# A four-part transformer step on one core: constants of the first batch in groups on two queues, DVE's norm, products of zeros, zero fills at a later step

## The chip, the core and the metric

The program runs on one core of a Trainium2 chip. Five engines work on their own instruction streams and meet at semaphores: PE (TensorE, matrix products), DVE (VectorE), ACT (ScalarE), POOL (GpSimd) and SP, which here only issues DMA transfers. ACT and POOL can issue transfers too. The metric is the device time of one execution in microseconds; less is better.

## The reference, cut to what matters

```python
x = x + sampled_attention(ctx, ctx, layernorm(x), mask)   # L0: offsets from the query, two sampled keys each
x = x + experts0(layernorm(x))                            # 32 experts, 4 per token
x = x + cross_attention(layernorm(x), ctx, ctx)           # L1: 16 heads, layernorm of its own
x = x + experts1(layernorm(x))                            # 8 experts, 2 per token, 20 balancing rounds

# inside sampled_attention, per batch
K, V = ctx @ Wk.T + bk, ctx @ Wv.T + bv
Qp   = q @ Wq.T + bq
off  = Qp @ Woff.T + boff
loc  = mod(ref + off + arange(Q), (1 - mask).sum(-1) - 1)  # a place among the keys
i0   = floor(place(loc)); i1 = i0 + 1                      # values at i0 and i1 are blended
```

x is 4 x 512 x 128, the context 4 x 154 x 128.

## The kernel before, in words

**The prologue.** SP issues sixteen loads of constants and of batch 0's rows, all counted by the semaphore `consts_in` (L460 to L468), then nineteen late loads counted by `late_in` (L475). ACT, DVE, POOL and PE each wait for all sixteen before their first work on data. Each engine then runs a list of pieces for batch 0, written out by hand: `FIRST_DVE`, `FIRST_ACT`, `FIRST_PE`, `FIRST_POOL`. In order of the data: statistics of the rows on DVE (piece 0, L1164, L1167), reciprocal deviation on ACT (1, L827, L828), the normed rows `xn0` on ACT (2, L833, with a shift made by DVE, L1178), transposes on PE (3, L1901), copy `xnT` on ACT (L845), query projection on PE (4, L1906), copy `qT` on ACT (L848), offsets on PE (6, L1917), then `v`, wrapping and `vi` on DVE (7 and the pieces by name, L1208 to L1219), the index `ibf` on DVE and ACT (L1222, L854), and its store by SP (L498).

Beside it runs the table of keys and values: PE multiplies the context with `wkv` (L1927, the "tab1" and "tab0" halves), DVE adds biases and takes differences (L1233, L1235), POOL splits them into bf16 parts `T1` (L617 to L621), ACT scales one of these to `T2` (pieces 15 and 16, L861). DVE also counts the mask (piece 5, L1191 to L1197). `qhg` is the query in rows (PE L1912, DVE L1202), `dxT` the transposed fractions (PE L1936, ACT L866).

**The loop of 80 steps** (20 per batch). For step g, SP loads the indices spread over partitions into one of five slots of `oh` ("spread", L508 and L509), once the sample that used the slot five steps ago is done. DVE compares them with the partition number (`one_hot`, L1479, two steps ahead), PE multiplies with the tables (`sample`, L2048 and L2052), ACT, PE and DVE bring the samples into scores, POOL weighs values. Pieces for the next batch and routing pieces for the batch before are slotted into steps.

**Zero fills.** SP also writes zeros behind the routed rows of each of 32 experts (`fill_ends`, L491 and L494), two a step from step `FIRST_FILLS_STEP` = 66 on, the last six after the loop. Before the first, SP waits for `tables_made`: DVE makes `efilli` (L1283) in a routing piece of batch 1 that falls in step 64. The place of each fill is read into registers (L491), then a transfer is issued (L494). Tiles of part 1 are loaded after the fills and after the scatters of POOL.

**Unread products.** Between the balancing rounds of the last part PE multiplies two constants into a bank that nobody reads (`unread`, L2272).

Of the kernel before, what the change touches and what calls it, by code (L numbers as in the profile page):

```python
# [16 lines left out]
P = 128  # L17
# [44 lines left out]
FIRST_PE = ("tab1", 3, 4, 6, "tab0", 9, 16)  # L62
FIRST_ACT = (1, 2, 3, 4, 11, 15, 16, 17)
FIRST_DVE = (0, 2, 5, "tab1", 7, "turns", "wrap", "place", "fraction", "tab0", 9)
DVE_PREPS = {7: (), 8: (7,), 9: ("turns", "wrap"), 10: ("place", 9), 14: ("fraction",)}
# [19 lines left out]
TAIL_PAIRS = (32, 34, 36, 38)  # L85
FIRST_FILLS_STEP = 66
LAST_SCORES, LAST_SHARE, LAST_WEIGH, CTX_TURN, CTX_READ, CTX_OUT, X1_SUM, X1_DEV = 0, 1, 2, 3, 4, 5, 6, 7
# [15 lines left out]
LANES_MADE = 4  # L103
UNREAD_BANK = 3
UNREAD_ROUND, UNREAD_PICK, UNREAD_RANK, UNREAD_TABLE = 7, 20, 10, 10
GATHERED = [16 * K0 * B // 2] * QT + [0] * 2
# [43 lines left out]
LOAD_STEPS = [8 + 4 * n for n in range(EXPERT_LOADS)]  # L150
N_CONSTS, N_LATE = 16, 19
INDEX_STEP = 17
# [25 lines left out]
def seq_kernel(nc, a, out):  # L178
    ctx = ExitStack()
    with ctx:  # L180
# [169 lines left out]
        with ExitStack() as raw_ctx:  # L350
# [54 lines left out]

        names = """consts_in late_in experts0_in consts_made
            var0 rs0 shifts_ready xn0_ready bias_added tails prep_ps prep_read placed index_ready index_out tab_f tab_split tab_ready
# [10 lines left out]
            xg_ps xgh_ready xgl_ready gate_ps upp_ps sg1_ready h1_ready hT1_ps hT1_ready y1_ps yo_ready  # L418
            sk_row_in sk_row_exp sk_row_ln sk_part_max sk_col_max sk_col_spread sk_col_in sk_col_exp
            sk_part_sum sk_col_sum sk_col_ln sk_col_inv sk_ones""".split()  # L420
# [38 lines left out]
        def _(sp):  # L459
            sp.dma_start(XR[:, 0:QT], a["x"][0:1].rearrange("a (t p) d -> p (a t) d", p=P)).then_inc(s["consts_in"], 16)  # L460
            consts = [(ident[:], a["ident"]), (wq0[:], a["wq0"]), (bq0[:], a["bq0"]), (bcol[:], a["bcol"]), (cx[:], a["cx"]),
                      (mski[:], a["mask"]),
                      (woff[:], a["woff"]), (pcol[:], a["pcol"]), (jmask[:], a["jmask"]), (locrow[:], a["locrow"]),
                      (wkv[:], a["wkv"]), (bkv[:], a["bkv"]), (vrow[:], a["vrow"]), (vtail[:], a["vtail"]),
                      (bkvp[:], a["bkvp"])]
            assert len(consts) + 1 == N_CONSTS
            for dst_, src in consts:
                sp.dma_start(dst_, src).then_inc(s["consts_in"], 16)  # L468
            late = [(XR[:, QT:], a["x"][1:].rearrange("a (t p) d -> p (a t) d", p=P)), (irow[:], a["irow"]), (upper[:], a["upper"]), (bo[:], a["bo"]), (wo[:], a["wo"]), (gw0[:], a["gw0"]),
                    (eb0[:], a["eb0"]), (ebase[:], a["ebase"]), (efill[:], a["ebase"]), (vtailp[:], a["vtailp"]), (lower[:], a["lower"]),  # L470
# [41 lines left out]
            for g in range(ALL_STEPS):  # L512
                b, n = divmod(g, STEPS)
                if n == INDEX_STEP and b + 1 < B:
                    store_index(b + 1)
                spread(g)
                if g in LOAD_STEPS:
                    load_experts(LOAD_STEPS.index(g))
                if g >= FIRST_FILLS_STEP:
                    fill_ends(2 * (g - FIRST_FILLS_STEP), 2)  # L520
            for n in range(ALL_STEPS - FIRST_FILLS_STEP, E0 // 2):
                fill_ends(2 * n, 2)

# [64 lines left out]
        def _(pool):  # L588
            pool.memset(nil[:], 0.0).then_inc(s["consts_made"], 1)
            pool.memset(rmask[:, QT, :], 0.0).then_inc(s["consts_made"], 1)  # L590
            pool.wait_ge(s["consts_in"], 16 * N_CONSTS)
            c = Steps(pool, s["pool_step"])

            def prep(b, n):
                if n == 0:
                    for i in range(2):
                        if b:
                            pool.wait_ge(s["prep_ps"], prep_use(b - 1, "tab1") + 1)
                        src = cx[:, b, P + i:P + i + 32].unsqueeze(2).to_broadcast([D, 32, GH])
                        pool.tensor_copy(ctail[:, i, :].rearrange("p (r j) -> p r j", j=GH), src).then_inc(s["tails"], 1)  # L600
# [221 lines left out]
        def _(act):  # L822
# [13 lines left out]
            def prep(b, n):  # L836
                rows = XR[:, b * QT:(b + 1) * QT]
                if n == 1:
                    deviation(NA, "0", b + 1)
                if n == 2:  # L840
                    norm_apply(NA, rows, xn0, b, "xn0").then_inc(s["xn0_ready"], 1)
# [4 lines left out]
                if n == 4:  # L846
                    act.wait_ge(s["prep_ps"], prep_turn(b, "qT") + 1)
                    act.activation(qT[:], prep_bank(b, "qT"), ACT.Identity, bias=bcol[:, 0:1]).then_inc(s["prep_read"], 1)  # L848

# [7 lines left out]
                if n in T2_SLOTS:  # L857
                    act.wait_ge(s["tab_ready"], 2 * b + 1)
                    for j in T2_SLOTS[n]:
                        at = slice(32 * j, 32 * j + 32)  # L860
                        last = act.mul(T2[:, b % 2, :, :, at], T1[:, b % 2, :, 1, :].rearrange("p n (g r) -> p n g r", g=NG)[:, :, :, at],  # L861
                                       jmask[:, j:j + 1])
                    last.then_inc(s["t2_ready"], 1)
# [94 lines left out]
            def score_exponentials(q):  # L958
                act.wait_ge(s["sc_in"], q + 1)
                act.activation(ee[:], sc[:], ACT.Exp, scale=0.5 * INV_SQRT).then_inc(s["sc_exp"], 1)  # L960

            act.preload_act_table_set("natural_log_exp_and_others")
            act.wait_ge(s["consts_in"], 16 * N_CONSTS)
            for n in FIRST_ACT:
# [135 lines left out]
            for it in range(SINK):  # L1100
                if it in SHIFTED:
                    act.wait_ge(s["sk_row_in"], SHIFTED.index(it) + 1)
                    act.activation(sE[:], sR[:], ACT.Exp).then_inc(s["sk_row_exp"], 1)
                if it == 0:
                    act.wait_ge(s["sk_col_in"], 1)
                    act.activation(sG[:], sQ[:], ACT.Exp).then_inc(s["sk_col_exp"], 1)
                if it == SINK - 1:
                    act.wait_ge(s["sk_row_in"], len(SHIFTED) + 1)
                    act.activation(srow[:, 2, :], srow[:, 1, :], ACT.Ln).then_inc(s["sk_row_ln"], 1)
                if it + 1 == SINK or it + 1 in SHIFTED:  # L1110
# [5 lines left out]
            act.wait_ge(s["sk_row_in"], len(SHIFTED) + 2)  # L1116
            act.activation(sE[:], sR[:], ACT.Exp).then_inc(s["sk_row_exp"], 1)
            act.preload_act_table_set("silu_and_others")
# [39 lines left out]
        def _(dve):  # L1158
            dve.wait_ge(s["consts_in"], 16 * N_CONSTS)
            dve.wait_ge(s["consts_made"], 2)  # L1160
# [22 lines left out]
            def prep(b, n):  # L1183
                rows = XR[:, b * QT:(b + 1) * QT]
                length, minus_length, rlength = len3[:, b, 1:2], len3[:, b, 2:3], len3[:, b, 3:4]
                if n == 0:
                    if b == 1:
                        dve.wait_ge(s["late_in"], 16 * N_LATE)
                    norm_stats(c, NA, rows, "var0")
                if b == 0 and n == 5:  # L1190
                    c.tick(dve.tensor_tensor(offset[:], bcol[0:HK, 1:2], pcol[0:HK, 2:3], ALU.add))  # L1191
                    for i in range(B):
# [32 lines left out]
                for i, (at, use, ch) in enumerate(table_slots(b, 13, 15)):  # L1225
                    if n == at:
                        tabf = xnT[:] if b else first_tabs[0]
                        dve.wait_ge(s["prep_ps"], prep_turn(b, use) + 1)
                        if i:
                            dve.wait_ge(s["tab_split"], 2 * b + 1)  # L1230
# [504 lines left out]
            for it in range(SINK):  # L1735
                if it in SHIFTED:
# [8 lines left out]
                    if it == 0:  # L1745
                        dve.reduce_max(scol[:, 0, :], sR[:].rearrange("p t e -> p e t"), AX_X).then_inc(s["sk_part_max"], 1)
                        dve.wait_ge(s["columns_turned"], 3)
                        dve.reduce_max(smx[:], PS[0:E1, 0, 0:P], AX_X).then_inc(s["sk_col_max"], 1)
                    dve.wait_ge(s["sk_row_exp"], SHIFTED.index(it) + 1)
                c.link(dve.reduce_sum(rowsum, sE[:], AX_X))  # L1750
# [23 lines left out]

            dve.wait_ge(s["sk_row_ln"], 1)
            c.link(dve.tensor_tensor(sQ[:], sR[:], over_experts(srow[:, 2, :]), ALU.subtract))
# [3 lines left out]
            c.link(dve.tensor_scalar(keepm[:], sR[:], EXP_FLOOR, None, ALU.is_ge))  # L1780
            dve.wait_ge(s["sk_row_exp"], len(SHIFTED) + 1)
            c.link(dve.tensor_tensor(sE[:], sE[:], keepm[:], ALU.mult))
# [105 lines left out]
        def _(pe):  # L1888
            pe.wait_ge(s["consts_in"], 16 * N_CONSTS)

# [4 lines left out]
            def prep(b, n):  # L1895
# [7 lines left out]
                if n == 4:  # L1903
                    prep_free(b, "qT")
                    bank = prep_bank(b, "qT")
                    pe.matmul(bank, wq0[:], xnT[:], start=True, stop=True).then_inc(s["prep_ps"], 1)  # L1906
                if n == 9:
# [10 lines left out]
                for at, use, ch in table_slots(b, 12, 14):  # L1918
                    if n == at:
                        prep_free(b, use)  # L1920
                        bank = prep_bank(b, use)
                        if ch:
                            pe.wait_ge(s["tails"], 2 * b + 2)
# [132 lines left out]
            def turn_samples(m):  # L2056
# [5 lines left out]
                last.then_inc(s["pt_ps"], 1)  # L2062

            for n in FIRST_PE:
                prep(0, n)
            pe.wait_ge(s["prep_read"], prep_use(0, "dxT") + 1)
            for g in steps():
# [391 lines left out]
```

## Time and profile before

| | |
|---|---|
| median of 3 runs | 816.29 us (810.79 to 819.57) |
| profiled execution | 817.03 us |
| its span, first to last instruction | 815.0 us |
| mean granted TensorE clock | 0.931 |
| busy shares of the span | PE 78%, DVE 68%, POOL 51%, ACT 44% |
| chain of waits by engine | PE 38%, DVE 31%, POOL 8%, issue 7%, DMA 6%, SP's queue 5%, ACT 4% |

Times in the profile are microseconds from the span's start. A row of a timeline gives start and length, engine, line, operation, output and input, how often it is merged (x4), and in brackets how long the engine was idle before and what ended that. "SPq" is SP's queue of DMA issues. The chain of waits goes back from the last instruction to what released it at each step. A granted clock of 1.00 is what the throttle allows; whether the engine runs at 1.2 or 2.4 GHz is seen in the length of equal products.

### The profile page before, as it was taken

To read this page: it belongs to the slowest core of one execution; us is meant where nothing else is said; L and a number is where in the kernel's file an instruction comes from. 1 tells how busy PE (TensorE), PEld (TensorE's weight loads), DVE (VectorE), ACT (ScalarE), POOL (GpSimd) and SP (SyncE) were. 2 spreads that over 40 slices of the span, in tenths; PEclk is the share of its full clock that TensorE was granted. 3 is DMA by queue.
4 is the path that set the end of the run, shared out by engine and by line. 5 is a ranking of instruction groups with operands and counts; after the bars stand their busy time and mean duration, and the time that the engine had idled before them with its cause. 6 is when DMAs were issued, how large, how long until landed. Compare 5 with 4: busy or idle time off the path is not lost.

```text
span 815.0 us, 14482 instructions
## 1 busy us (share of the span) xinstructions
PE 639.6 (78%) x4300; PEld 418.3 (51%) x4328; DVE 557.8 (68%) x1533; ACT 357.5 (44%) x829; POOL 411.8 (51%) x436
## 2 busy tenths in 40 slices
PE   3699789887757677898987787778737767999990
PEld 1244345334323377887975444435323325888880
DVE  2569879899768786778856676867457776444443
ACT  2245435435413458777753444444421012555552
POOL 2316737579738663554535686775300004766741
PEclk9999999999989889999998999999959997999995
DMA  6699998677559485465647011100030000111216
GB/s 173 193 340 321 334 301 274 210 251 233 159 163 305 125 239 142 145 208 147 190 127 264 25 29 30 35 1 14 13 116 2 1 0 27 49 47 46 50 30 164
DMA packets 129332, 112.55 MB, mean 138 GB/s; under 512 B 12197, under 2 KB 122282, under 8 KB 128874
## 3 DMA queue, kind: packets, MB, share of 16 engines
q1 hardware_dynamic: 102570, 86.58, 34.2%
q0 software_dynamic: 7168, 15.61, 6.6%
q10 hardware_dynamic: 19520, 9.44, 4.1%
q8 instruction: 38, 0.62, 0.3%
q14 instruction: 36, 0.29, 0.1%
HBM read 84.19 MB, written 24.77 MB: 134 GB/s over the span
## 4 chain that ended last, share of the span: by engine, by line
PE 38%; DVE 31%; POOL 8%; issue 7%; DMA 6%; SPq 5%; ACT 4%; DVEq 1%; ACTq 0%; POOLq 0%
PE PS L2359 4%; DVE NMp L1578 4%; PE PS L2164 4%; PE PS L2335 3%; PE PS L2340 3%; DMA oh<-index 3%; DVE oh L1479 3%; PE PS L2177 3%; PE PS L2350 2%; PE PS L2234 2%; PE PS L2236 2%; PE PS L2148 2%; POOL vv L655 2%; PE PS L2132 1%; DVE pkr L1418 1%
## 5 line engine op out<-in xcount | busy, mean ns | idle before, releaser
L1479 DVE TENSOR_SCALAR oh<-oh,pcol 128x2560 bf16<-128x2560 bf16 x80 | 79.7, 997 | 32.1 <-DMA oh<-index 30.5
L660 POOL DMA_INDIRECT xs<-xn,row x64 | 70.7, 1104 | 47.6 <-DVE row L1339 20.0
L712 POOL DMA_INDIRECT yb<-ys,yrow x64 | 62.4, 975 | 58.9 <-PE PS L2164 22.2
L803 POOL DMA_INDIRECT xg<-xrows,tok x39 | 37.5, 961 | 100.0 <-DVE tok L1837 88.4
L2061 PE MATMUL PS<-ident,gs 128*128 128x128 f32 x320 | 53.4, 291 | 33.0 <-ACT vv L979 32.6
L979 ACT COPY vv<-PS 128x256 f32<-128x256 f32 x80 | 31.2, 390 | 90.9 <-DVE pk L1514 89.2
L2061 PEld LDWEIGHTS PS<-ident,gs 128*128 128x128 f32 x320 | 34.7, 144 | 69.7 <-issue 69.0
L2164 PE MATMUL PS<-xT,wgu 128*96 128x128 f32 x512 | 70.3, 283 | 0.0
L2052 PE MATMUL PS<-oh,T 128*32 128x512 bf16 x960 | 69.9, 399 | 0.3
L2048 PE MATMUL PS<-oh,T 128*128 128x512 bf16 x212 | 62.2, 397 | 9.2 <-DVE oh L1479 7.2
L971 ACT COPY gs<-PS 128x512 f32<-128x512 f32 x80 | 46.6, 582 | 49.0 <-PE PS L2052 48.5
L2164 PEld LDWEIGHTS PS<-xT,wgu 128*96 128x96 f32 x512 | 63.3, 172 | 0.0
L1578 DVE TENSOR_REDUCE NMp<-PS 128x4 f32<-128x616 f32 x64 | 49.1, 795 | 8.5 <-PE PS L2132 7.7
L2177 PE MATMUL PS<-wd,h 96*128 x256 | 43.0, 292 | 14.4 <-DVE h L1627 12.3
L808 POOL DMA_INDIRECT zrows<-yo,dst x39 | 38.6, 990 | 29.7 <-DVE yo L1868 26.4
L655 POOL TENSOR_TENSOR vv<-vv,coef 128x640 f32<-128x640 f32 x30 | 44.5, 1487 | 15.8 <-DVE oh L1479 15.1
L1863 DVE TENSOR_TENSOR h<-sg,PS 128x512 f32<-128x512 f32 x39 | 26.9, 689 | 33.8 <-PE PS L2340 32.6
L2272 PE MATMUL PS<-upperb,irowb 128*128 128x512 bf16 x173 | 45.1, 408 | 0.0
L2177 PEld LDWEIGHTS PS<-wd,h 96*128 96x128 f32 x256 | 35.0, 198 | 19.1 <-issue 18.4
L2052 PEld LDWEIGHTS PS<-oh,T 128*32 128x32 bf16 x960 | 18.6, 97 | 45.8 <-issue 37.7
L2359 PE MATMUL PS<-wd,hT 128*128 x312 | 41.4, 276 | 0.7 <-DVE yo L1868 0.6
L1493 DVE COPY wgu<-w 128x192 f32 x128 | 30.9, 281 | 12.1 <-issue 5.0
(410 smaller groups left out, 1568.2 us busy)
## 6 DMA issues: line engine op xcount, KB each, us to landing
oh<-index SPq DMA_DIRECT2D x80, 512.0 KB, 4.1
oh<-index SPq DMA_DIRECT2D x80, 128.0 KB, 5.4
x<-xs SPq DMA_DIRECT2D x128, 64.0 KB
ys<-y ACTq DMA_DIRECT2D x64, 128.0 KB
w<-in_w SPq DMA_DIRECT2D x8, 384.0 KB, 5.4
xs<-nil SPq DMA_DIRECT2D x7, 320.0 KB
xs<-nil SPq DMA_DIRECT2D x32, 64.0 KB
wg1r<-in_wg SPq DMA_DIRECT2D x1, 2048.0 KB, 8.4
```

Source lines behind the costliest of these rows:

```text
L655: pool.tensor_tensor(v, v, w, ALU.mult).then_inc(s["vw_ready"], 1)
L660: pool.indirect_dma_start(xs[:], bass.IndirectOffsetOnAxis(ap=row0[:, QT * b + t, k:k + 1], axis=0), xn1[:, b % 2, t, :], None).then_inc(s ...
L712: pool.indirect_dma_start(yb[:, b % 2, t, k, :], None, ys[b // 2][:], bass.IndirectOffsetOnAxis(ap=yrow0[:, QT * b + t, k:k + 1], axis=0))\
L971: act.copy(gs[:, g % 2, :], PS[:, 5 + g % 2, :]).then_inc(s["g_ev"], 1)
L1479: dve.tensor_scalar(rows, rows, pcol[:, 0:1], None, ALU.is_equal).then_inc(s["oh_main"], 1)
L1578: dve.reduce_max(nm[:, t, :, MAX_COLUMN], src, AX_X).then_inc(s["mx_used"], 1)
L2048: pe.matmul(o, T2[:, b % 2, p, n // NK, :], oh[:, slot, GH, :], start=(p == 0), stop=False, skip_group_check=True)
L2052: last = pe.matmul(o[32 * j:32 * j + 32, :], T1[:, b % 2, p, 0, 32 * h:32 * h + 32], oh[:, slot, j, :], start=False, stop=(p == 2), skip_g ...
L2061: last = pe.transpose(PS[:, PT_BANK[m % len(PT_BANK)], t * P:(t + 1) * P], gs[:, m % 2, t * P:(t + 1) * P], ident[:])
L2164: last = pe.matmul(PS[0:I0, GU_BANKS[m % 2], (2 * v + i) * P:(2 * v + i + 1) * P], wgu0[:, m % WBUFS, i, v * I0:(v + 1) * I0], xT0[:, m % ...
L2177: last = pe.matmul(PS[:, ROWS_BANK, i * P:(i + 1) * P], h0[:, u % 2, i * P:(i + 1) * P], wd0[:, bass.ds(expert[2 * u + i] * D, D)], start= ...
L2359: last = pe.matmul(PS[:, 7, 0:P], hT1[:, n % 2, j * P:(j + 1) * P], wd[:, bass.ds(cols[n], P)], start=(j == 0), stop=(j == CHUNKS - 1))
```

## The change

- `consts_in` becomes three semaphores. `rows_in` counts batch 0's rows, `pcol` and `ident`, issued first by SP. `queries_in` counts nine: six more from SP and `bkvp`, `vrow`, `jmask` from ACT's queue. `keys_in` counts four from ACT's queue: batch 0's context, `wkv`, `bkv`, `vtail`. ACT issues the four before its table load and the three behind it. The context of the other batches becomes the first late load; POOL waits for the late loads before it copies batch 1's tails.
- Waits: DVE and ACT begin on `rows_in`, POOL on `keys_in`, PE on the memset of `nil`. DVE waits for `queries_in` before its tables and before the mask, PE before the query projection and the second table, ACT before `qT` and `T2`; PE waits for `keys_in` before the first table.
- Batch 0's normed rows are made by DVE (`rows`: subtract the mean, multiply), not by ACT. DVE's order becomes statistics, rows, shift, first table, mask; ACT makes T2 (15, 16) before the index (11).
- PE multiplies zeros (bf16, 128 x 512, into bank 6, unread): 14 before its first piece, 2 after the transposes, 2 after the query projection, 8 after `qhg`, 22 after `dxT`.
- Zero fills begin at step 69, three a step; none is left after the loop.
- In the balancing rounds two of ACT's semaphores are joined in one, with the counts of the waits adjusted.

```diff
-FIRST_ACT = (1, 2, 3, 4, 11, 15, 16, 17)
-FIRST_DVE = (0, 2, 5, "tab1", 7, "turns", "wrap", "place", "fraction", "tab0", 9)
+FIRST_ACT = (1, 3, 4, 15, 16, 11, 17)
+FIRST_DVE = (0, "rows", 2, "tab1", 5, 7, "turns", "wrap", "place", "fraction", "tab0", 9)
-FIRST_FILLS_STEP = 66
+FIRST_FILLS_STEP, STEP_FILLS = 69, 3
+UNREAD_START, UNREAD_BETWEEN = 14, {3: 2, 4: 2, 9: 8, 16: 22}
-N_CONSTS, N_LATE = 16, 19
+N_ROWS, N_QUERIES, N_KEYS, N_LATE = 3, 9, 4, 20
...
         def _(sp):
-            sp.dma_start(XR[:, 0:QT], ...).then_inc(s["consts_in"], 16)
-            consts = [(ident[:], a["ident"]), (wq0[:], a["wq0"]), (bq0[:], a["bq0"]), (bcol[:], a["bcol"]), (cx[:], a["cx"]),
-                      (mski[:], a["mask"]),
-                      (woff[:], a["woff"]), (pcol[:], a["pcol"]), (jmask[:], a["jmask"]), (locrow[:], a["locrow"]),
-                      (wkv[:], a["wkv"]), (bkv[:], a["bkv"]), (vrow[:], a["vrow"]), (vtail[:], a["vtail"]),
-                      (bkvp[:], a["bkvp"])]
+            sp.dma_start(XR[:, 0:QT], ...).then_inc(s["rows_in"], 16)
+            sp.dma_start(pcol[:], a["pcol"]).then_inc(s["rows_in"], 16)
+            sp.dma_start(ident[:], a["ident"]).then_inc(s["rows_in"], 16)
+            queries = [(wq0[:], a["wq0"]), (bcol[:], a["bcol"]), (mski[:], a["mask"]), (woff[:], a["woff"]), (locrow[:], a["locrow"]),
+                       (bq0[:], a["bq0"])]
+            for dst_, src in queries:
+                sp.dma_start(dst_, src).then_inc(s["queries_in"], 16)
-            late = [(XR[:, QT:], ...
+            late = [(cx[:, 1:], a["cx"][:, 1:]), (XR[:, QT:], ...
...
                 if g >= FIRST_FILLS_STEP:
-                    fill_ends(2 * (g - FIRST_FILLS_STEP), 2)
-            for n in range(ALL_STEPS - FIRST_FILLS_STEP, E0 // 2):
-                fill_ends(2 * n, 2)
+                    first = STEP_FILLS * (g - FIRST_FILLS_STEP)
+                    fill_ends(first, min(STEP_FILLS, E0 - first))
...
         def _(pool):
-            pool.wait_ge(s["consts_in"], 16 * N_CONSTS)
+            pool.wait_ge(s["keys_in"], 16 * N_KEYS)
...
         def _(act):
-                if n == 2:
+                if n == 2 and b:
                     norm_apply(NA, rows, xn0, b, "xn0").then_inc(s["xn0_ready"], 1)
...
+            for dst_, src in ((cx[:, 0:1], a["cx"][:, 0:1]), (wkv[:], a["wkv"]), (bkv[:], a["bkv"]), (vtail[:], a["vtail"])):
+                act.dma_start(dst_, src).then_inc(s["keys_in"], 16)
             act.preload_act_table_set("natural_log_exp_and_others")
-            act.wait_ge(s["consts_in"], 16 * N_CONSTS)
+            for dst_, src in ((bkvp[:], a["bkvp"]), (vrow[:], a["vrow"]), (jmask[:], a["jmask"])):
+                act.dma_start(dst_, src).then_inc(s["queries_in"], 16)
+            act.wait_ge(s["rows_in"], 16 * N_ROWS)
...
         def _(dve):
-            dve.wait_ge(s["consts_in"], 16 * N_CONSTS)
+            dve.wait_ge(s["rows_in"], 16 * N_ROWS)
...
+                if n == "rows":
+                    norm_apply(NA, rows, xn0, "0", b + 1).then_inc(s["xn0_ready"], 1)
                 if b == 0 and n == 5:
+                    dve.wait_ge(s["queries_in"], 16 * N_QUERIES)
...
         def _(pe):
-            pe.wait_ge(s["consts_in"], 16 * N_CONSTS)
+            pe.wait_ge(s["consts_made"], 1)
+            def unread_zeros(n):
+                zeros = nil[:].bitcast(BF16)[:, 0:P]
+                for _ in range(n):
+                    pe.matmul(PS[:, 6, :].rearrange("p (a c) -> p a c", a=QT), zeros, zeros.unsqueeze(1).to_broadcast([P, QT, P]),
+                              start=True, stop=True)
...
+            unread_zeros(UNREAD_START)
             for n in FIRST_PE:
+                if n == 3:
+                    pe.wait_ge(s["rows_in"], 16 * N_ROWS)
                 prep(0, n)
+                unread_zeros(UNREAD_BETWEEN.get(n, 0))
```

## Rows read from the trace of the kernel before

**Rows 1.** Chain of waits, first 40 us: start us, length us, engine and line
```profile
0.75 0.44 SPq L460
...
7.47 2.80 DMA bkvp<-in_bkvp
...
11.00 2.04 PE PS L1927 x4
...
14.19 1.09 PE PS L1901 x4
...
15.94 2.09 PE PS L1906 x2
...
18.79 2.01 PE PS L1917 x2
...
20.92 0.76 DVE v L1208
...
25.68 1.95 DMA index<-ibf
...
32.89 0.90 DVE oh L1479
...
33.93 1.44 PE PS L2048 x3
```

**Rows 2.** Timeline of the start, all engines: start, length, instruction, idle before
```profile
0.75 1.28 ACT L962 ACT_TABLE_LOAD   x1 [0.75 <-PEq L2451]
...
10.30 0.87 DVE L1164 BATCH_NORM_STATS2 sta<-XR 128x6 f32<-128x128 f32 x4 [10.30 <-DMA bkvp<-in_bkvp]
...
12.25 0.16 DVE L1178 SCALAR_TENSOR_TENSOR shifta<-mva,rstda 128x4 f32<-128x4 f32 x1 [0.67 <-ACT rstda L828]
12.33 0.15 DVE L1191 TENSOR_TENSOR offset<-bcol,pcol 80x1 f32<-80x1 f32 x1
...
15.23 0.39 DVE L1233 TENSOR_TENSOR vv<-PS,bkvp 128x256 f32<-128x256 f32 x1
...
18.74 1.15 POOL L621 TENSOR_TENSOR T<-vv,T 128x512 bf16<-128x512 f32 x1
...
25.50 2.12 ACT L861 ACTIVATE T<-T,jmask 128x384 bf16<-128x384 bf16 x4
```

**Rows 3.** Timeline of TensorE, batch 1's transposes and query projection inside the loop
```profile
43.35 0.63 PE L1901 MATMUL PS<-ident,xn 128*128 128x128 f32 x4 [0.21 <-ACT xn L833]
...
45.81 1.02 PE L1906 MATMUL PS<-xnT,wq 128*128 128x512 f32 x2
```

**Rows 4.** Windows: stretch, length, busy of five engines, granted clock, DMA share, GB/s
```profile
0.00:10.30 10.30, 0.00 (x0) 0.00 (x0) 0.00 (x1) 1.28 (x1) 0.47 (x6) 1.00 0.64 174
10.30:16.00 5.70, 4.33 (x11) 2.44 (x11) 4.65 (x23) 2.73 (x7) 0.52 (x2) 1.00 0.93 264
```

**Rows 5.** Timeline of SP's DMA issues, end of the loop (L494 are fills)
```profile
216.11 0.36 SPq L508 DMA_DIRECT2D oh<-index  x1
...
230.33 0.93 SPq L494 DMA_DIRECT2D xs<-nil  x2
231.31 0.43 SPq L508 DMA_DIRECT2D oh<-index  x1
...
265.42 0.50 SPq L508 DMA_DIRECT2D oh<-index  x1
```

**Rows 6.** Timeline of DVE, the same stretch
```profile
229.22 0.17 DVE L1283 CAST efilli<-efill 1x32 int32<-1x32 f32 x1
...
236.36 0.89 DVE L1479 TENSOR_SCALAR oh<-oh,pcol 128x2560 bf16<-128x2560 bf16 x1 [5.37 <-DMA oh<-index]
...
271.52 0.89 DVE L1479 TENSOR_SCALAR oh<-oh,pcol 128x2560 bf16<-128x2560 bf16 x1 [0.17 <-DMA oh<-index]
```

**Rows 7.** Chain of waits, a later norm on DVE (four tiles)
```profile
457.98 1.12 DVE xn L1173 x4
```

**Rows 8.** Timeline of TensorE, unread products in the balancing stage
```profile
661.65 4.48 PE L2272 MATMUL PS<-upperb,irowb 128*128 128x512 bf16 x20
```

## Prediction: how the time will move

> **What bounds the kernel now.** I read the chain of waits from the start first. It shows one long serial chain before the sampling loop (80 steps, each fed by the one-hot rows `oh`). SP issues the constants one after another, from 0.75 us to 7.47 us; the sixteenth, `bkvp`, lands at 10.27, and only then does any engine begin, since all wait for all sixteen. Norm, transposes, query projection, offsets and index follow; the first `oh` operation starts at 32.89, the first sample at 33.93 [rows 1]. The timeline of that stretch gives what hangs beside the chain [rows 2]. Nothing overlaps this prologue, so a microsecond taken out of it is a microsecond of the run, as long as the loop behind is only shifted. It is: in the loop the next thing waited for is always the work of an earlier step, never a fixed time.
>
> The same matmul at two places tells TensorE's level. In the prologue two 128x512 products (L1906) take 2.09 us, batch 1's in the loop 1.02; four transposes 1.09 against 0.63 [rows 1, 3]. The windows give a granted clock of 1.00 for the prologue [rows 4], so no throttle explains the factor two: it is that between 1.2 and 2.4 GHz, and the prologue runs at the lower.
>
> Then SP's timeline at the end of the loop. Spread 66 (the two `oh` loads of a step) goes out at 216.11; then SP stands until the first zero fills at 230.33, and spread 67 follows at 231.31 [rows 5]. DVE's timeline says why: `efilli`, the wait in front of the first fill, is written at 229.22, and DVE then idles 5.37 us, until 236.36, for the late `oh` [rows 6].
>
> **The change, part by part.** *Rows first.* DVE and ACT now wait for three loads: batch 0's rows, `pcol`, `ident`. The pitch of SP's issues is (7.47 - 0.75) / 15 = 0.45 us [rows 1], so `ident` is issued at 1.65. The index store took 1.95 us to land with the engines idle, `bkvp` 2.80 under load [rows 1]: 3.6 or 4.5 us. I take 4.5, for ACT's queue now loads at the same time. From DVE's start to the reciprocal deviation it was 12.25 - 10.30 = 1.95 us [rows 2]. DVE then scales the four tiles itself; the same four operations took 1.12 us later [rows 7]. So `xn0` is ready at 4.5 + 1.95 + 1.12 = 7.6.
>
> The Trainium skill (Trainium Kernel Development and Optimization, Key Constraints) says that transfers issued from SP, ACT and POOL share the same 16 engines and interleave, so a second queue saves only issue time. In the first 10.3 us those engines were busy 64% [rows 4], so issue was part of the limit; by the rule alone seven issues of 0.45 come off, some 3 us, and the earlier start of the rows must come from waiting for three loads.
>
> *Zeros and table.* TensorE now does 14 products of zeros from about 1 us. Twenty such products took 4.48 us at the upper level, 0.224 each [rows 8]; at the lower the first sample's three took 1.44 [rows 1], at most 0.48 and with the last one's latency (twice 0.22 or so) out about 0.40. So they end between 4.1 and 6.6. The keys' four loads are issued by ACT by 2.1 us and in by 5; POOL copies the tails. The first table follows: 14.19 - 11.00 = 3.2 us at the lower level [rows 1], about 1.7 at the upper (estimate from the halved pairs above). I take a rise of the level during the 14 and 7.6 for the table's end; with the whole run low it is 9.8, then ahead of the transposes on PE's queue.
>
> *Projections.* From transposes to DVE's `v` it was 20.92 - 14.19 = 6.73 [rows 1]. At the upper level the transposes give back 0.46 and the two products (L1906, L1917: same form) 1.07 each: 2.6. `v` could start at 7.6 + 4.1 = 11.7. The pairs of zeros after them (0.45 each) lie beside ACT's copies.
>
> DVE must be free by then. Its first table now waits for the queries' nine loads. ACT's seventh issue comes after its table load of 1.28 [rows 2]: 0.75 + 6 x 0.45 + 1.28 = 4.7, in by 7.5 (2.80 later). The table's two operations (0.4 each) run from 7.9, the mask sums take 15.23 - 12.33 = 2.9 [rows 2], so DVE is free at 11.7 too. I take 11.85 for `v`. Behind DVE's wait queue the sums and `v` itself: with queries as late as all constants were (10.3), `v` slips to 14.0.
>
> *Moved ahead of the index.* ACT now makes T2 (2.12 us) before `ibf`. From DVE's table to POOL's last split it was 18.74 + 1.15 - 15.23 = 4.7 [rows 2], so T2 runs from 12.6 to 14.7, while `ibf` is wanted some 4 us after `v`, at 15.8. It is hidden with 1.1 us to spare; without that cover it costs up to 2.12.
>
> From `v` to the first `oh` operation nothing changes: 32.89 - 20.92 = 11.97 [rows 1], so 23.8 in place of 32.89: **9.0 us**. The late loads, 20 issues from about 4.8, are in by 17, before the `oh` loads begin at 18.6. TensorE's last 22 zeros start near 17.4 and take 4.9 us at 0.224: over before the sample wants PE at 24.9. Should PE still be at the upper level there, the first sample is quicker, but its followers wait for `oh` transfers; I count nothing, bounds 0 and 1.
>
> *Zero fills.* They now start at step 69, three a step. Spreads 67 to 69 no longer stand behind `efilli`: their slots come free about 2.5 us apart after 216.11, so DVE's 5.37 us idle [rows 6] goes. What is late next is SP itself: first fills at 230.33 again, three of them at 0.47 (two took 0.93 [rows 5]), spread 70 at 231.75. SP's pace after the stall was (265.42 - 231.31) / 12 = 2.84 per step [rows 5]; a third fill makes it 3.31, so spread 79 leaves at 231.75 + 9 x 3.31 = 261.5, against 265.42: **3.9 us**. The last `oh` operation stood at 271.52, a landing after its load [rows 5, 6], and moves with it. With 0.25 more for the extra register load it is 1.6; with the DVE stall as the whole limit it is 5.4 at most.
>
> *Nothing:* the joined semaphore of the balancing rounds replaces waits one for one; fewer fills after the loop lie behind POOL's scatters.
>
> **Sum.** 9.0 + 3.9 = 12.9 us off the profiled execution's 817.03 gives 804.1. That execution is 0.7 above the median of the three runs.
>
> **The rivals.** *The fills give nothing.* If a third fill costs 0.89 instead of 0.47, SP's ten groups eat the stall: spread 79 at 265.4 as before, 817.0 - 9.0 = 808.0. For it: one pitch of SP in the loop is measured, with two fills. Against: a fill is just another issue.
>
> *The rows come no earlier.* If the two queues' packets interleave so that the three loads finish with all the others at 10.3, only the norm (0.8) and the level (2.6) help: 3.4 + 3.9, 809.7. Against: rows and `ident` are first in SP's queue. The interleaving of the Trainium skill named above (Trainium Kernel Development and Optimization, Key Constraints), taken to its end, is this rival; by it the time is this 809.7.
>
> *TensorE stays low.* If products of zeros don't raise the level, 48 of them are paid at 0.40. Table end 9.8, `v` at 16.8, then PE: second table, `qhg`, 8 zeros until 25.0, transposes 25.8, 22 zeros until 34.7, where the first sample stood at 33.93 [rows 1]. The prologue loses 0.7, the fills give 3.9: 813.8. For it: in the prologue before, PE's products at 15.94 and 18.79 still take 2.09 and 2.01, some 5 and 8 us after its first one [rows 1]. Against: the burst of [rows 8] is at the upper level; but its operands are not zero.
>
> *Slower: the zeros block the first sample.* At the low level and without overlap between products, 0.63 each (0.40 plus one latency), the same sum puts the first sample at 45.8; 11.9 lost, 3.9 won: 825.0. It turns slower than before where the sample starts after 33.93 + 3.9 = 37.8, a pitch of 0.47. Against: the 20 products of [rows 8] overlap.
>
> **How the numbers follow.** Forecast 0.68, fills nothing 0.13, rows no earlier 0.08, TensorE low 0.07, slower 0.04. The forecast's own bounds: prologue 6.8 (queries at 10.3: 14.0 + 12.0 = 26.0) to 10 (the sample quicker too), fills 1.6 to 5.4, which is 801.6 to 808.6; the three runs before lie up to 5.5 from their median, so a median of some runs may add 3 either way. The range 798 to 811 leaves out both rivals of a low TensorE and the tails, 0.2 together. About one per cent, 8 us, is what a measurement of this kernel can tell from no change: faster needs less than 808.1, which holds for nearly all of the forecast's 0.68 and half of the fills' rival: 0.73. Same 0.23, slower 0.04.
>
> **What would show it.** In the profile after: DVE's first BATCH_NORM near 4.5, the L1906-like products at about 1.0, `v` near 11.9, the first `oh` near 23.8; zeros ending before it. SP's last spread before the fills without a gap from step 66 to 69, no DVE idle of 5 us there, three fills a step at about 3.3 us. Products of 2.09 in the prologue, or a first sample that waits for zeros, would make the prediction wrong; so would an unchanged distance from 216 to 271.5.

## The result, and the profile after

The changed kernel takes 812.15 us (median of 20 runs), the kernel before 818.83 in the same comparison: 0.9918 [0.9897, 0.9938], some 6.7 us less. The forecast was 12.9 us less, 804.1 with a range to 811: the direction held, the forecast gain was about double the measured one, and the time lies outside the range and inside the one per cent that the prediction called no change. The profiled execution is 814.13 us (span 812.3, granted clock 0.931), 2.9 less than the one of before.

These landmarks are read from the timelines of the profiled executions. The forecasts of the two distances are those of before less the prediction's 3.9; SP's step is the mean behind the first fills.

| us from the span's start | before | forecast | after |
|---|---|---|---|
| DVE's first statistics | 10.3 | 4.5 | 4.59 |
| `xn0` starts to be scaled, transposes start | 12.45, 14.19 | 6.5, 7.6 | 6.54, 7.80 |
| DVE's first table | 15.23 | 7.9 | 8.91 |
| `v` | 20.92 | 11.85 | 14.46 |
| first `oh` operation | 32.89 | 23.8 | 25.58 |
| first sample | 33.93 | 24.9 | 27.44 |
| spread 66 to the last `oh` operation | 55.4 | 51.5 | 54.3 |
| `efilli` to spread 79 | 36.2 | 32.3 | 34.4 |
| SP's step with fills, mean | 2.84 | 3.31 | 3.50 |

The timeline of DVE in the prologue of the kernel after, which answers to [rows 1, 2]:

```profile
4.59 0.87 DVE L1173 BATCH_NORM_STATS2 sta<-XR 128x6 f32<-128x128 f32 x4 [4.59 <-DMA ident<-in_ident]
...
6.54 1.11 DVE L1182 TENSOR_SCALAR xn<-XR,mva,rstda 128x128 f32<-128x128 f32 x4 [0.67 <-ACT rstda L829]
...
8.91 0.42 DVE L1247 TENSOR_TENSOR vv<-PS,bkvp 128x256 f32<-128x256 f32 x1 [1.18 <-DMA bq<-in_bq]
...
9.90 0.66 DVE L1205 CAST mskf<-gs 80x154 f32<-80x154 int32 x1
10.60 0.31 DVE L1206 TENSOR_REDUCE len<-mskf 80x1 f32<-80x154 f32 x1
10.94 0.86 DVE L1205 CAST mskf<-gs 80x154 f32<-80x154 int32 x1
...
12.18 0.29 DVE L1205 CAST mskf<-gs 80x154 f32<-80x154 int32 x1
...
12.85 0.86 DVE L1205 CAST mskf<-gs 80x154 f32<-80x154 int32 x1
...
14.46 0.72 DVE L1220 SCALAR_TENSOR_TENSOR v<-PS,offset,locrow 80x512 f32<-80x512 f32 x1
...
25.58 1.71 DVE L1493 TENSOR_SCALAR oh<-oh,pcol 128x2560 bf16<-128x2560 bf16 x1 [4.54 <-DMA oh<-index]
```

The rows land at 4.59 and the norm follows as forecast. Two things go wrong behind it: the first table waits until 8.91 for the last of the queries' loads (`bq0`, SP's ninth issue), and the four casts of the mask take 0.66, 0.86, 0.29 and 0.86 us. DVE is busy from 8.91 to `v` without a gap, so both delays are on the path. POOL's timeline of the same kernel shows what ran beside the casts:

```profile
9.86 0.61 POOL L618 CAST T<-vv 128x512 bf16<-128x512 f32 x1 [4.29 <-DVE vv L1249]
10.56 1.15 POOL L619 TENSOR_TENSOR vv<-vv,T 128x512 f32<-128x512 f32 x1
11.77 0.61 POOL L621 CAST T<-vv 128x512 bf16<-128x512 f32 x1
12.46 1.15 POOL L622 TENSOR_TENSOR T<-vv,T 128x512 bf16<-128x512 f32 x1
```

The three long casts end at 10.56, 11.80 and 13.71, each 0.1 behind an end of POOL's (10.47, 11.71 and 13.61). PE's timeline of the same stretch answers to [rows 1, 3]:

```profile
1.00 4.79 PE L1908 MATMUL PS<-nil 128*128 128x512 bf16 x14 [1.00 <-POOL rmask L589]
5.71 1.10 PE L1951 MATMUL PS<-wkv,ctail 128*128 128x256 f32 x4
...
9.10 1.12 PE L1928 MATMUL PS<-xnT,wq 128*128 128x512 f32 x2 [0.24 <-ACT xnT L846]
...
11.01 1.08 PE L1939 MATMUL PS<-qT,woff 128*80 128x512 f32 x2 [0.35 <-ACT qT L851]
...
19.79 4.91 PE L1908 MATMUL PS<-nil 128*128 128x512 bf16 x22
27.44 0.81 PE L2072 MATMUL PS<-oh,T 128*128 128x512 bf16 x3 [2.73 <-DVE oh L1493]
```

The projections take 1.12 and 1.08 in place of 2.09 and 2.01: TensorE is at the upper level after the zeros. But the offsets are done near 12.1 and DVE reads them at 14.46. At the end of the loop, SP's timeline of the kernel after answers to [rows 5]:

```profile
215.34 0.36 SPq L508 DMA_DIRECT2D oh<-index  x1
...
225.31 1.44 SPq L494 DMA_DIRECT2D xs<-nil  x3
226.80 0.43 SPq L508 DMA_DIRECT2D oh<-index  x1
...
258.34 0.47 SPq L508 DMA_DIRECT2D oh<-index  x1
```

Spreads 67 to 69 (from 215.34 on) pass before the fills, as meant. Then nine steps of SP take 258.34 - 226.80 = 31.5 us, 3.50 each in the mean (the median is 3.43). The next rows of after and before compare the `oh` operations behind `efilli` and what DVE waits for there (view of one line, by what the engine sat idle for). After:

```profile
L1493 DVE TENSOR_SCALAR oh<-oh,pcol x13: 879/886/1073, 225.7 to 265.2; 128x2560 bf16<-128x2560 bf16 x13
its engine sat idle before it (us, times) until:
  DMA oh<-index: 9.8, 7
```

Before, in the same view:

```profile
L1479 DVE TENSOR_SCALAR oh<-oh,pcol x13: 855/886/1082, 236.4 to 271.5; 128x2560 bf16<-128x2560 bf16 x13
...
  DMA oh<-index: 11.5, 9
```

The 5.37 us of [rows 6] are gone as one wait, yet the waits for spreads still add up to 9.8, where before it was 11.5 in all.

### The profile page after: what moved, and what is told of

Same layout as the page of the kernel before. It is cut to its first block, busy times and chain, and to the rows that moved or that the text cites. A ratio compares the mean times of both kernels' runs of the same rounds, so it can differ in the third digit from the quotient of the medians.

```text
span 812.3 us, 14609 instructions
## 1 busy us (share of the span) xinstructions
PE 648.1 (80%) x4376; PEld 420.3 (52%) x4376; DVE 563.7 (69%) x1537; ACT 356.3 (44%) x825; POOL 411.1 (51%) x436
## 4 chain that ended last, share of the span: by engine, by line
PE 36%; DVE 34%; POOL 8%; issue 7%; DMA 7%; ACT 4%; SPq 3%; DVEq 1%; ACTq 0%; POOLq 0%
PE PS L2387 4%; DVE NMp L1592 4%; DMA oh<-index 4%; PE PS L2192 3%; PE PS L2363 3%; PE PS L2368 3%; DVE oh L1493 3%; PE PS L2205 3%; PE PS L2378 2%; PE PS L2262 2%; PE PS L2264 2%; PE PS L2176 2%; POOL vv L656 2%; DVE pkr L1432 1%; DVE ctok L1449 1%
## 5 line engine op out<-in xcount | busy, mean ns | idle before, releaser
L2072 PE MATMUL PS<-oh,T 128*128 128x512 bf16 x240 | 68.2, 395 | 2.7 <-DVE oh L1493 2.7
L2387 PEld LDWEIGHTS PS<-wd,hT 128*128 128x128 f32 x312 | 37.9, 192 | 1.1 <-issue 1.1
```

Source lines behind the costliest of these rows:

```text
L2072: pe.matmul(o, T2[:, b % 2, p, n // NK, :], oh[:, slot, GH, :], start=(p == 0), stop=False, skip_group_check=True)
L2387: last = pe.matmul(PS[:, 7, 0:P], hT1[:, n % 2, j * P:(j + 1) * P], wd[:, bass.ds(cols[n], P)], start=(j == 0), stop=(j == CHUNKS - 1))
```

## The experiments

The first three take the change apart; the others follow what it showed. The intervals of the ratios are some 3 to 5 us wide to either side, so a gain of 1 us in the prologue is read from the timelines and not from the total. All ratios are to the kernel before.

**The fills alone.** The kernel before with the new fills.

```diff
-FIRST_FILLS_STEP = 66
+FIRST_FILLS_STEP, STEP_FILLS = 69, 3
-                    fill_ends(2 * (g - FIRST_FILLS_STEP), 2)
-            for n in range(ALL_STEPS - FIRST_FILLS_STEP, E0 // 2):
-                fill_ends(2 * n, 2)
+                    first = STEP_FILLS * (g - FIRST_FILLS_STEP)
+                    fill_ends(first, min(STEP_FILLS, E0 - first))
```

> The kernel before with the zero fills alone moved (from step 69, three a step). Theory A (SP's own pace eats most of the stall): no 5 us idle of DVE between steps 64 and 67, but SP needs about 3.45 us a step from spread 70 to 79 instead of 2.84, so that the last `oh` operation stands 41 us behind `efilli` instead of 42.3, and the run is 1 us (0 to 2) shorter than before, ratio 0.998 to 1.000. Theory B (the price of the prediction): 3.9 us shorter, ratio 0.995. Theory C (the stall was hidden behind POOL): no DVE idle, but the last `oh` not earlier, ratio 1.000 and POOL without idle time.

Measured: 0.997 [0.9933, 1.0008]. SP's step is 3.40 (median), spread 66 to the last `oh` operation 52.1 us against 55.4 before.

**The prologue alone.** The changed kernel with the fills of before (the same diff, reversed).

> The changed kernel with the zero fills back at step 66, two a step. Theory A: the prologue alone gives nearly all, first `oh` operation at 25.6, DVE idle of some 5 us at step 66 again, ratio 0.992 to 0.994 (5 to 6.5 us shorter than before). Theory B (prologue and fills share the gain): 2.8 us shorter, ratio 0.996 to 0.997.

Measured: 0.9907 [0.9873, 0.9942], all that the whole change gives (0.9918). So nothing of the fills' 3.9 us can be seen in the total. Spread 66 to the last `oh` operation is 54.0 us here and 54.3 with the new fills.

**No zeros.**

```diff
-UNREAD_START, UNREAD_BETWEEN = 14, {3: 2, 4: 2, 9: 8, 16: 22}
+UNREAD_START, UNREAD_BETWEEN = 0, {}
```

> The changed kernel without the 48 products of zeros. Theory A (the zeros raise TensorE's level, but DVE hides most of that): products of the query at 2.09 us instead of 1.12, first table 3.2 instead of 1.8 and the transposes start near 8.9, `v` near 15.6 instead of 14.5, first `oh` near 26.7, the run 1 us (0.5 to 2) longer than the changed kernel. Theory B (the level's full 2.6 us plus the table's 1.1 show in the end): first `oh` at 29, 3.7 us longer. Theory C (zeros don't set the level): no difference in the products' lengths.

Measured: 0.9937 [0.9905, 0.997]. PE's timeline of this kernel:

```profile
10.33 2.07 PE L1928 MATMUL PS<-xnT,wq 128*128 128x512 f32 x2 [0.68 <-ACT xnT L846]
13.18 2.00 PE L1939 MATMUL PS<-qT,woff 128*80 128x512 f32 x2 [0.78 <-ACT qT L851]
```

Without zeros the same products take 2.07 and 2.00: the zeros do raise the level. But the offsets end 3 us later and the first sample comes at 28.23 instead of 27.44: 0.8 us, because DVE was busy until about 14.4 either way.

**The mask before the first table.** DVE's order is 0, rows, 2, 5, tab1; ACT's index goes ahead of T2 as before.

```diff
-FIRST_ACT = (1, 3, 4, 15, 16, 11, 17)
+FIRST_ACT = (1, 3, 4, 11, 15, 16, 17)
-FIRST_DVE = (0, "rows", 2, "tab1", 5, 7,
+FIRST_DVE = (0, "rows", 2, 5, "tab1", 7,
```

> The changed kernel with DVE's mask sums ahead of the first table again, and ACT's index ahead of T2, as in the kernel before. Theory A (the mask casts are slow because they run beside POOL's split of the table): each cast takes 0.24 us instead of up to 0.86, the sums 2.9 us instead of 4.6, `v` starts near 12.8 instead of 14.5, the first `oh` operation near 23.9 instead of 25.6, and the run is 1.7 us shorter than the changed kernel (ratio to before 0.990). Theory B (the casts are slow because the mask is still landing or DMA traffic is in the way): the casts stay at 0.66 to 0.86, and `v` starts at 14.5 or later because the table follows. Theory C (T2 behind the index is late for the first sample): `v` earlier, the first sample not.

Measured: 0.9921 [0.9884, 0.9958]. DVE's timeline:

```profile
8.67 0.23 DVE L1205 CAST mskf<-gs 80x154 f32<-80x154 int32 x1
...
12.39 0.75 DVE L1220 SCALAR_TENSOR_TENSOR v<-PS,offset,locrow 80x512 f32<-80x512 f32 x1
13.29 1.26 DVE L1224 TENSOR_SCALAR vi<-v,len 80x512 int32<-80x512 f32 x1
14.59 0.98 DVE L1226 SCALAR_TENSOR_TENSOR v<-vi,len,v 80x512 f32<-80x512 int32 x1
15.61 1.26 DVE L1227 TENSOR_SCALAR xn<-v,len 80x512 f32<-80x512 f32 x1
...
25.29 1.78 DVE L1493 TENSOR_SCALAR oh<-oh,pcol 128x2560 bf16<-128x2560 bf16 x1 [4.50 <-DMA oh<-index]
```

Away from POOL's split the four casts take 0.23 to 0.24, the sums 2.9 as in [rows 2], and `v` starts 2.1 us earlier. POOL's split now runs from 12.42 to 16.59, and it is the three operations behind `v` that stretch: 1.26, 0.98 and 1.26 for 0.48, 0.75 and 0.48. The loss went along with POOL; the first `oh` gains 0.3.

**POOL's split later.** The split waits until `vi` is placed.

```diff
+                        if b == 0 and i == 0:
+                            pool.wait_ge(s["placed"], placed(0, "left"))
```

(and ACT's index ahead of T2, as above)

> The changed kernel, but POOL starts to split batch 0's first table only when DVE has made `vi`, and ACT makes the index ahead of T2. Theory A (DVE's casts and single-operand operations stretch whenever POOL works on fp32 data beside them): all mask casts 0.24 us, all `vi` operations 0.48, mask sums 2.9, `v` near 12.8, the first `oh` operation near 23.9 instead of 25.6; 1.7 us off the changed kernel. Theory B (the stretch has another cause, e.g. loads landing): the casts stay long although POOL is idle. Theory C (POOL's split becomes the new wait): first `oh` at 23.9 but the first sample waits for T2 or the second table, near 27.

Measured: 0.9857 [0.9805, 0.9909]. DVE's timeline:

```profile
9.84 0.23 DVE L1207 CAST mskf<-gs 80x154 f32<-80x154 int32 x1
...
12.67 0.72 DVE L1222 SCALAR_TENSOR_TENSOR v<-PS,offset,locrow 80x512 f32<-80x512 f32 x1
13.53 0.48 DVE L1226 TENSOR_SCALAR vi<-v,len 80x512 int32<-80x512 f32 x1
...
16.93 1.09 DVE L1238 SCALAR_TENSOR_TENSOR dxf<-v,vi 80x512 f32<-80x512 f32 x1
...
23.88 1.56 DVE L1495 TENSOR_SCALAR oh<-oh,pcol 128x2560 bf16<-128x2560 bf16 x1 [2.99 <-DMA oh<-index]
```

Both stretches are gone, with the order of DVE as in the change, and the first `oh` stands at 23.88, where the prediction had put it (23.8); in part that is luck, as `v` is 0.8 later than forecast and the way from `v` to it 11.2 in place of 12.0. Only `dxf`, which now lies beside the moved split (from 16.69 on), takes 1.09 for 0.68. This run and the one before tell the cause apart: the sums were slow for what POOL did beside them, not for their place. In the total the gain over the change (0.9857 for 0.9918) is within the intervals.

**The mask in one sum.** One reduction over all four batches, without the casts.

```diff
-                    for i in range(B):
-                        c.link(dve.tensor_copy(mskf[:], mski[:, i]))
-                        c.link(dve.reduce_sum(len3[:, i, 0:1], mskf[:], AX_X))
+                    c.link(dve.reduce_sum(len3[:, :, 0], mski[:], AX_X))
```

> The changed kernel with the mask summed by one operation over the integers of all batches, no casts. Theory A: mask sums of 4.6 us become about 1.4, `v` then waits for the offsets' product and starts at 12.2 instead of 14.5; one or two `vi` operations meet POOL's split and stretch by up to 0.8 each; first `oh` near 24.0, 1.5 us off the changed kernel. Theory B (the time from `v` back is set by the queries' loads): `v` at 13.5 or later.

Measured: 0.9887 [0.9853, 0.992]. DVE's timeline:

```profile
9.58 0.79 DVE L1204 TENSOR_REDUCE len<-gs 80x4 f32<-80x616 int32 x1
10.40 1.00 DVE L1205 TENSOR_SCALAR len<-len 80x4 f32<-80x4 f32 x1
...
12.27 0.75 DVE L1218 SCALAR_TENSOR_TENSOR v<-PS,offset,locrow 80x512 f32<-80x512 f32 x1 [0.58 <-PE PS L1937]
```

The four sums take 0.79 in one, but the small operation behind them takes 1.00 for 0.17, beside POOL again. `v` now waits for PE: with DVE out of the way the zeros' gain is on the path. First `oh` at 23.19.

**One queue.** All of the first batch's constants go out on SP: rows, keys, queries.

```diff
+            for dst_, src in ((cx[:, 0:1], a["cx"][:, 0:1]), (wkv[:], a["wkv"]), (bkv[:], a["bkv"]), (vtail[:], a["vtail"])):
+                sp.dma_start(dst_, src).then_inc(s["keys_in"], 16)
-                       (bq0[:], a["bq0"])]
+                       (bkvp[:], a["bkvp"]), (vrow[:], a["vrow"]), (jmask[:], a["jmask"]), (bq0[:], a["bq0"])]
```

(and ACT's seven loads taken out)

> The changed kernel with all constants on SP's queue, in the order rows, keys, queries. Theory A (a second queue saves issue time only): rows land at 4.0 to 4.6 as now, the keys near 6, the queries near 10.5 instead of 8.9, `v` 1.6 later, the run 1.5 us longer than the changed kernel. Theory B (the bytes set the landing, not the issues): queries at 8.9 as now, no difference. Theory C (with one queue the rows land earlier by 0.5 or more, since nothing interleaves).

Measured: 0.9895 [0.9846, 0.9944]. DVE's timeline:

```profile
4.62 0.87 DVE L1171 BATCH_NORM_STATS2 sta<-XR 128x6 f32<-128x128 f32 x4 [4.62 <-DMA ident<-in_ident]
...
11.04 0.42 DVE L1245 TENSOR_TENSOR vv<-PS,bkvp 128x256 f32<-128x256 f32 x1 [3.28 <-DMA bq<-in_bq]
```

The rows land at 4.62 as with two queues: their early start comes from the wait on three loads. The second queue brings the table forward from 11.04 to 8.91, and the first `oh` from 28.05 to 25.58; in the total the two cannot be told apart.

**Two fills a step from step 69**, the last ten after the loop; and the same in the kernel before, by `FIRST_FILLS_STEP = 69` alone.

```diff
-FIRST_FILLS_STEP, STEP_FILLS = 69, 3
+FIRST_FILLS_STEP, STEP_FILLS = 69, 2
+            for first in range(STEP_FILLS * (ALL_STEPS - FIRST_FILLS_STEP), E0, STEP_FILLS):
+                fill_ends(first, STEP_FILLS)
```

> The changed kernel with two fills a step from step 69, the last ten after the loop. Theory A (SP's pace with three fills, 3.45 us a step, gave the gain back): SP at 2.75 us a step, the last `oh` operation stands 38 us (37 to 39) behind `efilli` instead of 41.2, and the end of the loop is 2 to 3 us earlier. Theory B (DVE and POOL set the pace there anyhow): 40 to 41 us, no difference. Theory C (ten fills after the loop hold up the tiles): first pair of part 1 not earlier.

> The kernel before with one number changed: its zero fills begin at step 69 instead of 66, two a step as before, the rest after the loop. Theory A (the stall and SP's pace are the whole cost): no idle of 5 us on DVE, SP at 2.75 us a step, the last `oh` operation 35 us behind `efilli` instead of 42.3, the run 7 us shorter than before (ratio 0.990 to 0.993). Theory B (the gain of two fills a step needs the new prologue): 38 us or more, ratio 0.995 or above.

Measured: 0.9782 [0.9732, 0.9832] on top of the new prologue, median 804.3; 0.9903 [0.9867, 0.994] in the kernel before. SP's timeline of the first, and its line of `oh` operations behind `efilli`:

```profile
223.31 0.92 SPq L494 DMA_DIRECT2D xs<-nil  x2
224.27 0.43 SPq L508 DMA_DIRECT2D oh<-index  x1
...
248.87 0.45 SPq L508 DMA_DIRECT2D oh<-index  x1
...
250.71 10.38 SPq L494 DMA_DIRECT2D xs<-nil  x12
```

```profile
L1495 DVE TENSOR_SCALAR oh<-oh,pcol x13: 856/886/2169, 223.9 to 256.9; 128x2560 bf16<-128x2560 bf16 x13
...
  DMA oh<-index: 0.2, 1
```

A step takes 2.73 ((248.87 - 224.27) / 9) and DVE waits 0.2 us for spreads in place of 9.8; spread 66 to the last `oh` operation falls from 54.3 to 47.8 us (48.4 in the kernel before with the same fills). From `efilli` it is 34.7, less than the 38 of theory A. So the third fill took back nearly all that the later start gave. The fills left over cost nothing visible: from the last `oh` operation to part 1's first pair it is 13.0 us, 12.7 before.

**Four fills a step**, steps 69 to 76.

```diff
-FIRST_FILLS_STEP, STEP_FILLS = 69, 3
+FIRST_FILLS_STEP, STEP_FILLS = 69, 4
-                if g >= FIRST_FILLS_STEP:
+                if FIRST_FILLS_STEP <= g < FIRST_FILLS_STEP + E0 // STEP_FILLS:
```

> The changed kernel with four fills a step, steps 69 to 76. Theory A (each fill costs SP 0.7 us of the step and SP sets the pace): 4.1 us a step from spread 70 to 77, the last `oh` operation 42 to 44 us behind `efilli` instead of 41.2, DVE idle for `oh` transfers some 12 us in all, the run 2 us longer than the changed kernel. Theory B (what the fills cost is their writing, 32 in either case): the same 41 us as with three.

Measured: 0.992 [0.9882, 0.9959], the same as three a step; `efilli` to the last `oh` operation 40.3 us (41.2 with three). Theory A's 4.1 us a step did not come: the step is 3.55 (median). SP's timeline shows a fill group and the load ahead of it:

```profile
230.24 0.52 SPq L509 DMA_DIRECT2D oh<-index  x1
231.28 1.91 SPq L494 DMA_DIRECT2D xs<-nil  x4
```

The fourth fill's own 0.53 (1.91 for 1.38) is nearly made up by a shorter gap ahead of the fills: 0.52 here, 0.89 with three, 0.69 with two. So the price of a fill is not one number, and why the gap is shortest with four is not shown. The traces speak against theory B, the writing of the fills: from issue to landing the larger load of a spread takes 4.0 us (median over these steps) with three a step and 3.9 with four, 4.5 with two, so the spreads leave late and do not land slowly. In the sum three or four a step make no difference: 30 or 32 fills stand in front of the last spread either way, where two a step from 69 leave 20.

**Together.** The mask in one sum, POOL's split later (with ACT's index ahead of T2) and two fills a step.

> The changed kernel with three edits: the mask summed by one operation, POOL's first split after `vi` with the index ahead of T2, two fills a step from step 69. Theory A (the gains add): first `oh` operation near 23.2, last one 35 us behind `efilli`, the run 9 us shorter than the changed kernel for the fills and 1 to 2 us more for the prologue, ratio to before 0.976 to 0.979. Theory B (the loop takes the prologue's part back, as it did with 6.5 us at the first sample and 5.2 at step 64): no better than the fills alone, 0.980.

Measured: 0.9792 [0.9734, 0.9849], median 801.92 against 818.98. It beats both kernels, but not the two fills alone (0.9782). The first `oh` stands at 23.9 as meant, 1.5 us earlier than there, but spread 66 only 0.3 earlier (208.83 for 209.08). That leans to theory B, that the loop takes the prologue's part back; with 2 us between executions of one kernel it decides nothing.

## Why the prediction missed, step by step

*The rows and the norm* held: 4.59, `xn0` scaled in 1.11, transposes at 7.80 (4.5, 1.12 and 7.6 in the forecast). So did *the zeros' effect on the level* (products of 1.12 and 1.08, table end 7.4), T2's cover (done at 15.77, `ibf` at 18.38) and the 22 zeros' end at 24.70 ahead of the sample. The rivals of late rows, a low TensorE and a blocked sample fell with that. The 0.40 for a product at the lower level does not follow from the prediction's own words (1.44 less twice 0.22, by three, is 0.33), but it was close: the weight loads of the first zeros start 0.43 apart, and the 14 end at 5.79, between its 4.1 and 6.6.

*Failed: "the mask sums take 2.9, so DVE is free at 11.7 too".* The 2.9 was read from [rows 2], from 12.33 to 15.23, where POOL did nothing beside them, as its timeline of before shows:

```profile
16.14 0.61 POOL L617 CAST T<-vv 128x512 bf16<-128x512 f32 x1 [5.29 <-DVE vv L1235]
```

Behind the first table they meet the split that this table releases, and DVE was busy until 14.46. Of the 2.6 us, 1.7 are the casts (2.67 in place of 4 x 0.24) and 1.0 is the queries' landing at 8.9 for 7.5; the rest, 0.1 the other way, is rounding in the forecast's own sum. The forecast took ACT's seventh issue at 4.7 for the last and 2.80 from issue to landing. ACT's issues went on beside its table load, the seventh at 3.39; the last to land was SP's `bq0`, issued at 4.62, and it took 4.3. That POOL's split is the cause is shown by the runs with the mask first and with the split later. The landing was the forecast's own bound (queries at 10.3) half come true.

*"From `v` to the first `oh` operation nothing changes"* holds when it is counted to the first sample: 13.0 us before and after (33.93 - 20.92 and 27.44 - 14.46). So the 2.6 us at `v` are the whole miss of the prologue: the first sample gained 6.5 us for the 9.0. The first `oh` operation itself moved by 7.3, but then took 1.71 for 0.89. POOL adds a bias to the rows at the time, in the first row before, in the second after:

```profile
31.84 1.25 POOL L611 TENSOR_TENSOR XR<-XR,bo 128x512 f32<-128x512 f32 x1
25.35 1.25 POOL L612 TENSOR_TENSOR XR<-XR,bo 128x512 f32<-128x512 f32 x1
```

The operation ends 0.69 us behind this addition in both (33.78 behind 33.09, 27.29 behind 26.60), and 0.68 to 0.70 behind an end of POOL's in all the other runs, so the first sample moved with POOL's work. No run took the addition away: that it holds the operation up is read from the rows and not shown by a change.

*The loop carries it on.* Spread 66 stood at 216.11 before and at 217.35 and 217.91 in the two other executions with the old prologue; at 210.88 after, and at 209.08 to 211.15 in the three others with the same prologue. From 210.88 that is 5.2 to 7.0 us, so nothing was lost on the way that an execution's own spread of some 2 us doesn't cover.

*Failed: "a third fill makes it 3.31", with 3.9 us gained.* The mean step was 3.50. Against the run with two fills a step the third cost 0.70 (medians of 2.73 and 3.43): 0.52 in the rows of the fills (1.38 for 0.86; the forecast had 0.47) and 0.20 in the gap ahead of them, in which SP reads their places into registers (0.89 for 0.69). The second part was the 0.25 that the prediction kept as a bound, at which it gave 1.6 us; measured, spread 79 follows `efilli` 1.9 us sooner than before. Measured from spread 66 to the last `oh` operation the fills gave 1.1 us after, 3.3 alone, and -0.3 against the prologue alone. So an unchanged distance from 216 to 271.5, which the prediction had named as a sign against it, all but came. In the total the rival "the fills give nothing" came too, by a price of 0.70 where it had asked for 0.89. *Also failed: "the DVE stall as the whole limit is 5.4 at most".* Two fills a step from 69 took 7.0 us out of the same stretch: beside the 5.37 the later waits for spreads go too, 11.5 in all before and 0.6 with them.

*The sum*: 6.5 and about 1 where 9.0 and 3.9 stood. Part 1's first pair starts at 278.3 for 284.2, and the medians differ by 6.7. The profiled executions end only 2.7 apart in span because this one took 534.0 us from there on, the one before 530.8. Whether the joined semaphore has a share in that was not tried alone: ten executions with it took 526.2 to 535.3, three without it 530.0 to 531.9.

## What to carry to other kernels

A duration read from a row holds for what the other engines did in that row: before moving an operation, look what runs beside its new place, and whether what now precedes it releases that work. Where an in-order queue feeds a loop, price everything that one more transfer brings, the register reads ahead of it too, and watch what the engine behind it waits: with two fills a step (2.73 us) DVE waited 0.2 us for spreads, with three (3.43) 9.8. Raising TensorE's level is worth only what the wait for its result was on the path.

## What was not expected of the hardware

DVE and POOL hold each other up by whole operations. Beside POOL's split a cast of 0.24 us took up to 0.86, a TENSOR_SCALAR of 0.48 took 1.26, an operation on 80x4 elements 1.00 for 0.17, while the mask's reductions stayed at 0.31 throughout. The Trainium skill (SBUF — State Buffer, section "SBUF: two separate sides") describes an SBUF port pair that DVE and GpSimd share as an exclusive lock: a GpSimd operation, or one of DVE's in a two-port mode or with two SBUF inputs (these only against a GpSimd operation that reads SBUF), takes it for the whole instruction, and the other waits. The trace agrees: the stretched casts end 0.1 us behind ends of POOL's operations, and POOL's own second difference took 1.48 beside DVE's stretched operations (the run with the mask first) for 1.15 elsewhere.

Products of zeros raise TensorE's level too. The prediction counted on it, with a rival against it: the projection behind them took 1.12 us, without them 2.07.
